# Another order of the first hops in a graph kernel: hop 0 in plain float32 first, biases by fp32r products, fewer small transfers

**Trace summary.** The page is one execution under the profiler, slowest core; times in us unless marked ns, Lnnn a source line. Parts: engine busy times, 40 slices in busy tenths (PEclk is TensorE's granted clock), DMA queues, the critical chain, the costliest instruction groups (busy, mean ns, idle before and its releaser), DMA issues.

```text
span 272.1 us, 6029 instructions
## 1 busy us (share of the span) xinstructions
PE 266.3 (98%) x1887; PEld 246.6 (91%) x1887; DVE 216.8 (80%) x615; ACT 191.6 (70%) x437; POOL 190.3 (70%) x412
## 2 busy tenths in 40 slices
PE   8999999999999999999999999999999999999992
PEld 3899999999999999999999999999999999999991
DVE  0677788888898888889888888988888888788994
ACT  2688677776667777666777766677766677767874
POOL 2567547788777777877778787777887777657533
PEclk9999999999999999999999999999999999999998
DMA  7858245749584378545764448844883347922214
GB/s 222 292 164 135 30 147 125 81 139 150 150 151 145 58 136 140 165 142 155 126 86 123 146 155 143 150 121 79 133 161 99 117 115 87 135 75 77 79 41 154
DMA packets 28758, 34.91 MB, mean 128 GB/s; under 512 B 7091, under 2 KB 16694, under 8 KB 28726
## 3 DMA queue, kind: packets, MB, share of 16 engines
q1 hardware_dynamic: 28016, 34.12, 56.7%
q10 hardware_dynamic: 710, 0.40, 0.5%
HBM read 26.09 MB, written 8.42 MB: 127 GB/s over the span
## 4 chain that ended last, share of the span: by engine, by line
PE 93%; DVE 2%; DMA 1%; POOL 1%; ACT 1%; issue 1%; POOLq 0%; ACTq 0%
PE ps_v L1123 30%; PE ps_y L1123 16%; PE ps_out L1123 14%; PE ps_h L1123 11%; PE ps_agg L1300 10%; PE ps_v L1233 3%; PE ps_v L1237 3%; PE ps_v L1235 3%; PE ps_agg L1123 2%; DMA WY_sb<-Wk_dram 1%; PE ps_y L1151 1%; PE ps_v L1151 1%; POOL rstd L1025 1%; DVE stats L865 0%; DVE y L878 0%
## 5 line engine op out<-in xcount | busy, mean ns | idle before, releaser
L1123 PE MATMUL ps_v<-WX_hi,XT_hi 128*128 128x512 f32 (+1 forms) x128 | 47.7, 373 | 0.0
L1123 PE MATMUL ps_v<-WX_lo,XT_hi 128*128 128x512 f32 (+1 forms) x128 | 47.4, 371 | 0.0
L1123 PE MATMUL ps_v<-WX_hi,XT_lo 128*128 128x512 f32 (+1 forms) x128 | 47.4, 371 | 0.0
L1040 POOL TENSOR_TENSOR XT_lo<-xt,XT_hi 128x512 fp32r<-128x512 f32 x32 | 41.3, 1293 | 5.4 <-DVE WX_lo L964 2.7
L1052 POOL TENSOR_TENSOR alpha<-exps,adjs 128x256 f32<-128x256 f32 x31 | 22.9, 740 | 30.3 <-ACT exps L477 30.0
L1056 POOL TENSOR_TENSOR alpha_lo<-alpha,alpha_hi 128x256 fp32r<-128x256 f32 x31 | 22.8, 734 | 18.4 <-ACT alpha_hi L486 18.4
L509 ACT ACTIVATE y<-res,offset,rstd 128x256 f32<-128x256 f32 x62 | 33.6, 590 | 0.8 <-POOL offset L1016 0.8
L1123 PE MATMUL ps_y<-WY_hi,XT_hi 128*128 128x258 f32 x112 | 34.1, 304 | 0.0
L1300 PEld LDWEIGHTS ps_agg<-adjs,y 128*128 128x128 f32 x248 | 32.0, 191 | 2.3
L1300 PE MATMUL ps_agg<-adjs,y 128*128 128x128 f32 x248 | 32.7, 275 | 0.0
L502 ACT ACTIVATE V_hi<-ps_v 128x512 fp32r<-128x512 f32 x32 | 19.1, 597 | 19.1 <-PE ps_v L1123 18.9
(11 more groups left out here) (177 smaller groups left out, 838.7 us busy)
## 6 DMA issues: line engine op xcount, KB each, us to landing
xt<-xt_dram SPq DMA_DIRECT2D x32, 256.0 KB, 5.3
nodes<-nodes_dram SPq DMA_DIRECT2D x32, 256.0 KB, 5.4
out_dram<-out_sb SPq DMA_DIRECT2D x30, 256.0 KB, 5.0
adjs<-adjs_dram SPq DMA_DIRECT2D x32, 128.0 KB, 5.3
spread<-si_rows_dram SPq DMA_DIRECT2D x29, 128.0 KB, 4.7
W_sb<-Wk_dram SPq DMA_DIRECT2D x2, 256.0 KB, 3.9
si_rows_dram<-scores SPq DMA_DIRECT2D x29, 1.0 KB, 3.6
WY_sb<-Wk_dram ACTq DMA_DIRECT2D x1, 256.0 KB, 4.1
```

The lines of the kernel that those rows point to most:

```text
L1040: pool.tensor_tensor(XT_lo[k % 7][:].rearrange("p c b i -> p (c b i)"), xt_sb[k % 4][:], XT_hi[k % 7][:].rearrange("p c b i -> p (c b i)") ...
L1123: last = pe.matmul(to, a, b, start=start and n == 0, stop=stop and n == 2, skip_group_check=True)
```

**Old kernel.**

| | before |
|---|---|
| time, median of 3 runs | 273.52 us (273.09 to 273.78) |
| the profiled execution: its own time, its span | 273.95 us, 272.1 us |
| TensorE matmul (PE), busy | 266.3 us, 98% of the span |
| TensorE weight load (PEld), busy | 246.6 us, 91% |
| VectorE (DVE) | 216.8 us, 80% |
| ScalarE (ACT) | 191.6 us, 70% |
| GpSimd (POOL) | 190.3 us, 70% |
| chain that ended last, by engine | PE 93%, DVE 2%, DMA 1%, POOL 1%, ACT 1% |
| mean granted clock of TensorE | 0.995 |

**Task.**

```python
def L0(X, A, Wv, bv, aw, ab, Wk, bk):
    Xw = X @ Wv + bv
    sj, si = Xw @ aw[:d, 0], Xw @ aw[d:, 0]
    e = leaky_relu(sj[:, None, :] + si[:, :, None] + ab[0], 0.2)
    alpha = A * exp(e)
    transition = alpha / (sum(alpha, -1, keepdims=True) + 1e-12)
    H, Xk = 0, X
    for k in range(3):
        H = H + Xk @ Wk[k] + bk[k]
        Xk = einsum('bij,bjd->bid', transition, Xk)
    return relu(H)

def L1(x, adj, w):
    return einsum('bno,of->bnf', einsum('bnm,bmf->bnf', adj, x), w)

x = layernorm(x + L0(x, adj, ...))
x = layernorm(x + L1(x, adj, w))
```

**Patch.** Hop 0 of pair 0 becomes the plain float32 product and moves to the front of TensorE's program; hops 2 and 1 of pair 0 become three-term products, and its scores come from hop 2, as with all later pairs. Warm-up products go from 9 to 8. ScalarE's queue brings W0 instead of W2; SyncE issues X0, Wv, W2, W1 and X1 without a wait. The attention's vectors, bv and ab travel as four columns behind the transposed Wv. ScalarE splits W2 (VectorE did) and runs one Exp at the start; the bias rows are split and summed by two fp32r products. Exponentials and alpha of pair 0 are kept in PSUM. The load of w, some later steps of single engines and the order of two steps at the end are moved.

```diff
@@ buffers
-        W1_sb = sb("W1_sb", [P, C, D + 2])
-        WY_sb = sb("WY_sb", [P, C, D + 2])
-        WvT_sb = sb("WvT_sb", [P, C, D])
+        W1_sb = sb("W1_sb", [P, C, D])
+        WY_sb = sb("WY_sb", [P, C, D])
+        WvT_sb = sb("WvT_sb", [P, C, D + 4])
-        vectors_sb = sb("vectors_sb", [P, C, 3])
-        ab_col = sb("ab_col", [P, 1])
-        ones = sb("ones", [HOPS, P])
+        ones = sb("ones", [HOPS, P], F32R)
+        bk_hi, bk_lo = sb("bk_hi", [HOPS, D], F32R), sb("bk_lo", [HOPS, D], F32R)
+        first_exps = ps_out[:, 1].rearrange("p (b i) -> p b i", b=PER)
+        first_alphas = ps_out[:, 0].rearrange("p (b i) -> p b i", b=PER)
@@ SyncE
                 if k == 4:
-                    sp.wait_ge(v1_done, 1)
+                    sp.wait_ge(h_done, 1)
...
             load_xt(0)
-            sp.dma_start(WvT_sb[:], WvT.rearrange("(c p) n -> p c n", p=P)).then_inc(WvT_loaded, DMA)
+            sp.dma_start(WvT_sb[:].rearrange("p c n -> p (c n)"), WvT).then_inc(WvT_loaded, DMA)
+            load_Wk(2)
             load_Wk(1)
-            sp.wait_ge(xt_loaded[0], DMA)
-            load_Wk(0)
             load_xt(1)
+            sp.wait_ge(Wk_loaded[0], DMA)
+            load_adjs(0)
             sp.wait_ge(Wk_loaded[2], DMA)
-            load_adjs(0)
-            sp.wait_ge(Wk_loaded[1], DMA)
             load_xt(2)
             load_xt(3)
             sp.wait_ge(xt_loaded[1], DMA)
             load_adjs(1)
-            sp.dma_start(w_sb[:], w.rearrange("(c p) n -> p c n", p=P)).then_inc(w_loaded, DMA)
+            load_xt(4)
             load_adjs(2)
             load_nodes(0)
@@ ScalarE
-            act.dma_start(WY_sb[:, :, 0:D], Wk[2].rearrange("(c p) n -> p c n", p=P)).then_inc(Wk_loaded[2], DMA)
-            act.dma_start(vectors_sb[:].rearrange("p c n -> p (c n)"), vectors).then_inc(vectors_loaded, DMA)
+            act.dma_start(W0_sb[:], Wk[0].rearrange("(c p) n -> p c n", p=P)).then_inc(Wk_loaded[0], DMA)
+            act.activation(exps[:, 0, 0:1], one, ACT.Exp)
             act.dma_start(bk_sb[:], bk).then_inc(bk_loaded, DMA)
-            act.dma_start(ab_col[:], ab.partition_broadcast(P)).then_inc(ab_loaded, DMA)
+            def wy_hi():
+                act.wait_ge(Wk_loaded[2], DMA)
+                act.activation(WY_hi[:, :, 0:D], WY_sb[:], ACT.Copy).then_inc(WY_hi_ready, 1)
...
             xt_hi(0)
             wx_hi(0)
+            wy_hi()
+            wx_hi(1)
+            bk_hi_of()
+            xt_hi(1)
+            xt_hi(2)
+            scores_of(0)
             v2_hi(0)
-            xt_hi(1)
-            first_scores()
-            xt_hi(2)
             leaky_of(0)
             exponentials(0)
             xt_hi(3)
             alpha_hi_of(0)
-            second_v2_hi(0)
-            wx_hi(1)
-            act.wait_ge(second_v2_lo_half_ready, 1)
             scores_of(1)
-            second_v2_hi(1)
+            v2_hi(1)
+            xt_hi(4)
...
             last_std2_of(0)
+            last_std2_of(1)
             late_normalise_from_psum(0)
-            last_std2_of(1)
             late_normalise_from_psum(1)
@@ VectorE
+            dve.wait_ge(WY_hi_ready, 1)
+            dve.tensor_tensor(WY_lo[:, :, 0:D], WY_sb[:], WY_hi[:, :, 0:D].bitcast(F32), ALU.subtract)
             dve.wait_ge(u_done, 1)
-            dve.tensor_copy(W1_sb[:, :, D:D + 2], ps_u).then_inc(u_ready, 1)
-            dve.tensor_copy(WY_sb[:, :, D:D + 2], ps_u).then_inc(u_ready, 1)
...
+            dve.tensor_copy(WY_hi[:, :, D:D + 2], ps_u).then_inc(u_ready, 1)
+            dve.wait_ge(u_ready, 1)
+            dve.tensor_tensor(WY_lo[:, :, D:D + 2], ps_u, WY_hi[:, :, D:D + 2].bitcast(F32),
+                              ALU.subtract).then_inc(WY_ready, 1)
+            dve.wait_ge(WX_hi_ready[1], 1)
+            dve.tensor_tensor(WX_lo[:, :, 0], W1_sb[:], WX_hi[:, :, 0].bitcast(F32), ALU.subtract).then_inc(WX_ready[1], 1)
...
+            bk_lo_of()
             shift_of_scores()
+            first_hop0_low()
+            first_hop1(0)
             v2_lo(0)
+            first_alpha()
+            first_hop1(1)
+            first_alpha_lo()
             bias_of_hops()
-            first_hop1()
-            first_alpha()
-            first_hop0()
-            first_alpha_lo()
-            second_v2_lo(0)
...
-            second_v2_lo(1)
+            v2_lo(1)
             inverse(0)
             first_v()
+            first_hop0()
             v1_lo(0)
             v2_lo(2)
@@ TensorE
+            def first_hop0(b):
+                pe.wait_ge(xt_loaded[0], DMA)
+                pe.wait_ge(Wk_loaded[0], DMA)
                 X = xt_sb[0][:].rearrange("p (c b i) -> p c b i", c=C, b=PER)
                 for c in range(C):
+                    last = pe.matmul(ps_h[:, b], X[:, c, b], W0_sb[:, c], start=b == 0 and c == 0, stop=c == C - 1,
                                      skip_group_check=True)
...
             def first_hop1(b):
-                pe.wait_ge(Wk_loaded[1], DMA)
-                pe.wait_ge(u_ready, 1)
-                last = first_product(ps_v[:, b, 0:D + 2], W1_sb, b)
+                pe.wait_ge(WX_ready[1], 1)
+                for c in range(C):
+                    last = product(ps_v[:, b, 0:D], (XT_hi[0][:, c, b], XT_lo[0][:, c, b]),
+                                   (WX_hi[:, c, 0], WX_lo[:, c, 0]), c == 0, c == C - 1)
+                last.then_inc(first_half_done if b == 0 else v1_done, 1)
...
             def sum_of_biases():
                 pe.wait_ge(ones_ready, 1)
-                pe.wait_ge(bk_loaded, DMA)
-                pe.matmul(ps_bias, ones[:], bk_sb[:], start=True, stop=True,
+                pe.wait_ge(bk_ready, 1)
+                pe.wait_ge(v2_lo_ready, 1)
+                pe.matmul(ps_bias, ones[:], bk_hi[:], start=True, stop=False, skip_group_check=True)
+                pe.matmul(ps_bias, ones[:], bk_lo[:], start=False, stop=True,
                           skip_group_check=True).then_inc(bias_done, 1)
...
-            keep_warm(ps_v[:, 0], 9)
-            first_hop2(0)
+            keep_warm(ps_v[:, 0], 8)
+            first_hop0(0)
             score_weights()
-            first_hop2(1)
+            first_hop0(1)
+            score_shift()
+            hop2_and_scores(0)
             first_hop1(0)
-            score_shift()
-            first_hop1(1)
-            sum_of_biases()
             pe.wait_ge(identity_ready, 1)
             spread_scores(0)
-            hop0(0)
+            first_hop1(1)
             hop2_and_scores(1)
+            sum_of_biases()
             pe.wait_ge(ones_columns_ready, 1)
             propagate_v2(0)
             spread_scores(1)
```

More of the change, by code:

```diff
@@ L16, with resnorm_graph_kernel @@
 NORM_EPS = 1e-5
-def resnorm_graph_kernel(nc, xt, adjs, nodes, WvT, vectors, ab, Wk, bk, w, si_rows, out):
+def resnorm_graph_kernel(nc, xt, adjs, nodes, WvT, Wk, bk, w, si_rows, out):
     PAIRS = nodes.shape[0]
@@ L148, in resnorm_graph_kernel @@
         shift_done = sem("shift_done")
+        bk_hi_ready = sem("bk_hi_ready")
+        bk_ready = sem("bk_ready")
         bias_done = sem("bias_done")
@@ L396, in step @@
                     load_adjs(k + 3)
-                if there(k + 9) and k >= -5:
+                if there(k + 9) and k >= -4:
                     load_xt(k + 9)
@@ L400, in step @@
                     load_adjs(4)
+                    sp.dma_start(w_sb[:], w.rearrange("(c p) n -> p c n", p=P)).then_inc(w_loaded, DMA)
                 if there(k - 3):
                     store(k - 3)
-            for k in range(-5, LAST + 2):
+            for k in range(-4, LAST + 2):
                 step(k)
@@ L431, in wx_hi, with bk_hi_of @@
                 act.wait_ge(Wk_loaded[n], DMA)
-                act.activation(WX_hi[:, :, 1 - n], (W0_sb, W1_sb)[n][:, :, 0:D], ACT.Copy).then_inc(WX_hi_ready[n], 1)
+                act.activation(WX_hi[:, :, 1 - n], (W0_sb, W1_sb)[n][:], ACT.Copy).then_inc(WX_hi_ready[n], 1)
+            def bk_hi_of():
+                act.wait_ge(bk_loaded, DMA)
+                act.activation(bk_hi[:], bk_sb[:], ACT.Copy).then_inc(bk_hi_ready, 1)
+            def wy_hi():
+                act.wait_ge(Wk_loaded[2], DMA)
+                act.activation(WY_hi[:, :, 0:D], WY_sb[:], ACT.Copy).then_inc(WY_hi_ready, 1)
             def scores_of(k):
                 act.wait_ge(y_done, k + 1)
+                if k == 0:
+                    act.wait_ge(shift_ready, 1)
                 act.activation(scores[k % 3][:].rearrange("p n b -> p b n"), hop2(k)[:, :, D:D + 2], ACT.Identity,
                                bias=shift[:]).then_inc(scores_ready, 1)
[L439 to L451, removed]
             def v2_hi(k):
@@ L472, in exponentials @@
                 act.wait_ge(leaky_ready, k + 1)
-                if k == 1:
-                    act.wait_ge(first_alpha_ready, 1)
                 if k > 1:
                     act.wait_ge(alpha_ready, k - 1)
-                act.activation(exps[:], leaky[:], ACT.Exp).then_inc(exp_ready, 1)
```

(91 more changed lines are left out.)

34 lines of the change are left out of this document (9 added, 25 removed).

**Effect.** Run time stayed within half a per cent, down by 0.27%.

| | before | after |
|---|---|---|
| time, median of 15 runs | 273.25 us (272.72 to 273.88) | 272.37 us (271.96 to 273.24) |
| ratio, 95% interval | | 0.9973 (0.9965 to 0.9981) |
| the profiled execution: its own time, its span | 273.95 us, 272.1 us | 272.39 us, 270.6 us |

The change is 0.27% faster, 0.74 us by the ratio. The spans of the two profiled executions differ by 1.5 us, twice as much: the trace of before happens to be of a run 0.7 us above its median.

A forecast was written before the change was run, and what follows sets the result against it. TensorE was taken to bound the kernel, busy for 98% of the span. From 273.52 us, 0.45 us for the head and 0.1 us for the end gave about 273.0 us; predicted 272.95 us, range 272.3 to 273.7.

The forecast's parts named there:

- within 0.3%: Whole kernel: the outcome class of a time within 0.3%, chance 0.58, beside 0.35 for faster and 0.07 for slower.
- 0.45 us from the head: TensorE's head: of 0.68 us less work, 0.45 us is kept after a wait of some 0.3 us for alpha_lo.
- Less TensorE work in the head: TensorE ahead of graph pair 1: products fall from 6.77 to 6.09 us, 0.68 us less.
- TensorE waits some 0.3 us for alpha_lo: Head, pair 0: TensorE is out of other work at about 13.7 us, alpha_lo ends at 14.0 us.
- The weights' splits fit ahead of their products: Head: splits of the weights finish before their products, as the transfers queue without a pause; no size given.
- 0.1 us at the end: End: last standard deviation no longer waits behind a 0.56 us normalisation on ScalarE, stores still leave one after another; 0.1 us.
- The shorter warm-up: Head, within the strongest way to slower: it leaves TensorE's first products slow, with late weights or split, for 274.5 us.

**Why the prediction was right in its time and only half right in its parts.**

The time forecast was 272.95 us, in 272.3 to 273.7, with "within 0.3%" the likeliest; measured were 272.37 us and a ratio of 0.9973 (0.9965 to 0.9981). It had 0.45 us from the head and 0.1 us from the end, from a time before of 273.52 us (273.25 us in the fifteen runs). The measured gain of 0.74 us has two parts of about equal size, and one of them was not forecast at all.

The sum is read from two traces whose TensorE rose to its higher level (2.4 GHz) early: that of the changed kernel (own time 272.39 us) and that of the kernel before with the vectors behind Wv and no wait of SyncE for X0, which in timing equals the kernel before (0.9995, interval 0.9985 to 1.0005; own time 273.11 us). propagate_v2(k) and propagate_v1(k) are the two propagations of pair k by alpha; alpha_lo(k) is the low part of its alpha, and the head is the work up to propagate_v2(0).

| chain of waits, start us | before, new transfers | after | ahead |
|---|---|---|---|
| first float32 product | 5.04 | 4.18 | 0.86 |
| propagate_v2(0) | 13.71 | 13.30 | 0.41 |
| propagate_v1(0) | 18.00 | 17.56 | 0.44 |
| aggregate products of pair 30 | 255.75 | 255.00 | 0.75 |
| own time | 273.11 | 272.39 | 0.72 |

1. **Less TensorE work in the head: there is less, but under half of the forecast, and it is not what sets propagate_v2(0) by itself (step 2).** The forecast was 0.68 us less. At the higher level float32 hop 1 takes 0.87 and 0.98 us for two graphs and the three-term one 0.71 and 0.71, and a bias sum of 0.62 us becomes 0.43 us, not 0.24. The three-term hop 2 takes 1.71 us behind its wait, not 1.44 (1.53 and 1.56 us in two traces where it didn't wait). In the pair of traces the head's work is 8.67 us before (13.71 less 5.04) and 8.39 us after (9.12 less the two waits below), 0.28 us less. With hop 1 and the bias sum back in float32 the trace of the changed kernel loses 0.45 us between the scores of pair 0 and pair 30; its ratio was 0.9984 (0.9973 to 0.9995) instead of 0.9973 (0.9965 to 0.9981), some 0.3 us, with intervals that overlap. The Trainium skill, "FP8 and Floating Point Precision", section "TensorE Precision Notes", counts four passes for a true FP32 product. An estimate from that page is 0.43 us for 256 columns at 2.4 GHz; float32 hop 1 agrees with 0.87 us for its two products, against 0.71 us for six fp32r ones.

2. **"TensorE waits some 0.3 us for alpha_lo": right in kind, 0.17 us by the chain; but the kernel before has such a wait too.** Of the signals for which propagate_v2(0) waits, alpha_lo's comes last. Its first product starts 0.25 to 0.27 us behind the end of alpha_lo in seven of the eight traces, the three with the old head among them, and 0.37 us behind it in the one with the float32 products back, where 0.50 us more work made TensorE the later one and the wait vanished. (The profile names no releaser at this place; this is read from the constant distance.) With the old head the wait stands in the first product's length in the chain, about 0.3 us for 0.12. So what brings propagate_v2(0) forward is pair 0's way from its scores to alpha_lo. The timeline of the kernel before with the new transfers, and a row of after:

```profile
9.90 0.26 ACT L436 ACTIVATE scores<-ps_v,shift 128x4 f32<-128x4 f32 x1 [0.85 <-PE ps_v L1144]
...
13.00 0.42 DVE L695 TENSOR_TENSOR alpha_lo<-alpha,alpha_hi 128x256 fp32r<-128x256 f32 x1
```

```profile
9.67 0.26 ACT L445 ACTIVATE scores<-ps_y,shift 128x4 f32<-128x4 f32 x1 [0.20 <-PE ps_y L1107]
```

alpha_lo ends at 13.04 us in after (12.62 and 0.42 us) and at 13.42 us here, 0.38 us sooner: the scores start 0.23 us sooner, and the way from there takes 3.37 us instead of 3.52. The cheaper products keep TensorE from being the later of the two; that without the earlier alpha_lo they would have gained nothing at this place is argued, not run.

3. **"The weights' splits fit ahead of their products": wrong.** W2 landed at 6.2 us, its wide split ended at 7.6 us and that of the score columns at 7.9 us, and TensorE stood for 0.56 us. By the old trace TensorE would have come to hop 2 at 8.8 us (4.94 us, and 2.00, 0.79, 0.97 and 0.12 us of products), so no wait was seen. But that trace had its weights late and its first product at TensorE's lower level (1.2 GHz). In the changed trace it started at 4.18 us and took 1.31 us, so the split, and not TensorE, set 7.93 us. In the four other traces with the new head the split ended at 7.5 to 7.6 us and TensorE waited for it 0.2 us or not at all, so 0.56 us is the size in one run. Of the 0.86 us earlier start and the 0.28 us of work saved, the two waits (0.56 and 0.17 us) took 0.73 us back: 0.41 us is left. That this is near the 0.45 us forecast is two errors that cancel.

4. **Missed: two pauses of TensorE behind the head.** This is the other half of the gain. GpSimd's part of the change, which the diff ahead does not show, makes it (a cut of it):

```diff
@@ GpSimd
-            for k in range(3):
+            for k in range(1, 5):
                 xt_lo(k)
-
-            pool.wait_ge(WX_ready[1], 1)
-            xt_lo(3)
             alphas(1)
             alpha_lo_of(1)
-            xt_lo(4)
...
                     alphas(k + 2)
+                    alpha_lo_of(k + 2)
                     if k == 0:
                         norm1(0)
-                    alpha_lo_of(k + 2)
```

The chain of waits of the kernel before, and under it that of the changed kernel:

```profile
20.25 1.66 PE ps_y L1123 x12
...
24.79 0.96 PE ps_h L1123 x6
25.74 0.03 issue
25.77 0.36 PE ps_v L1233
```

```profile
18.99 1.46 PE ps_y L1107 x12
...
23.33 0.95 PE ps_h L1107 x6
24.28 0.12 PE ps_v L1204
```

Twelve products take 1.66 us in one and 1.46 us in the other, and the first product of propagate_v2(2) 0.36 us in one and 0.12 us in the other. In such a chain a pause need not have a row of its own: it stands in the length of the group or of the first product. What ended them is on GpSimd's timeline of the kernel before:

```profile
15.55 1.30 POOL L1040 TENSOR_TENSOR XT_lo<-xt,XT_hi 128x512 fp32r<-128x512 f32 x1 [2.70 <-DVE WX_lo L964]
...
18.85 1.30 POOL L1040 TENSOR_TENSOR XT_lo<-xt,XT_hi 128x512 fp32r<-128x512 f32 x1
...
24.89 0.74 POOL L1056 TENSOR_TENSOR alpha_lo<-alpha,alpha_hi 128x256 fp32r<-128x256 f32 x1
```

GpSimd stood for 2.70 us behind the low part of W1, then worked the low part of X4 behind alpha_lo(1), until 20.15 us, just when TensorE came to it at about 20.1 us; and it did the four small steps of pair 0's norm ahead of alpha_lo(2), which ended at 25.63 us, just before propagate_v2(2) at 25.77 us. After the change the low part of X4 ends at 15.4 us and alpha_lo(2) at 23.6 us. With these orders put back (not GpSimd's wait for W1), and ScalarE's high half of hop 2 of pair 4 ahead of that of alpha(2) again, the changed kernel lost 0.61 us in the trace and 0.55 us, give or take 0.4, in time (0.9993, interval 0.9981 to 1.0005, instead of 0.9973). That is more than the kernel before had to lose, as the second pause became 0.38 us long and was 0.19 us there. From propagate_v1(0) to propagate_v1(2) the kernel before takes 14.57 us and the changed one 14.20 us, 0.37 us, of which the table has 0.31 us left at pair 30.

5. **"0.1 us at the end": wrong, nothing.** VectorE's last operation starts 0.42 us sooner, but the stores still leave SyncE one behind the other, and the last two begin to leave 12.5 us behind the aggregate products of pair 30 in either order. With the old order back the time was the same (0.9976, interval 0.9963 to 0.9988; this kernel also left out the Exp at the start).

6. **The shorter warm-up: no gain and no loss by itself.** The kernel before with eight products measured 1.0004 (0.9993 to 1.0015).

The main cause of the measured 0.27%, then, is two things of about 0.4 us each. TensorE, busy all the time, is rid of 0.37 us of pauses ahead of hop 2 of pair 4 and of propagate_v2(2), which the order of work on GpSimd made; the order put back shows it (0.55 us lost). And it starts propagate_v2(0) 0.41 us sooner, as pair 0's alpha_lo ends 0.38 us sooner and the cheaper products are done by then; the float32 products put back show their share in the trace (0.45 us lost), while the times only point to it (0.3 us, overlapping intervals). What the sooner first weights are worth by themselves wasn't run.

What stays open: the first weights landed at 4.7 to 4.9 us in three traces with W2 first, and by 4.5 us in five with W0 first, also without the Exp. By one trace each, the Exp is not the reason, nor are the packed vectors together with the wait for X0; which of the rest is, or chance, wasn't tried. Nor is it settled what W2 ahead of Wv is worth (0.9994, interval 0.9979 to 1.0010).

**What to carry to other kernels.**

Where one engine is busy throughout, look beyond its rows of waits for products longer than their like, 1.66 us for twelve beside 1.44: a pause hides there, and the order of work on an engine that is not the bottleneck makes it. Before a trace's head is used to price a change, ask whether its run was a usual one: this one was 0.7 us above its median, and its first product and its landing set the forecast of a wait the wrong way. Where a start follows the end of one operation by the same distance in trace after trace, that operation holds it, even if the profile names none. An earlier step at the end is worth something only if what leaves last, here the queue of stores, waits for it.

**What the runs showed of the hardware.**

TensorE's lower level ends at different times in runs alike: the same float32 product of four records right behind the warm-up took 2.00, 2.03 and 1.10 us in three kernels with the old head, and 1.31, 1.87, 1.10, 1.34 and 1.95 us in five with the new one. In the old head it is on the path: propagate_v2(0) starts at 14.52, 14.46 and 13.71 us. In the new head the split of W2 stands beside it as a floor, and the starts are 13.30, 13.43, 13.00, 13.22 and, with the float32 products put back, 13.83 us; the 13.00 is of the kernel with the later order put back, where W2 landed 0.3 us sooner.

The times fit this. Of 57 runs of the kernel before beside the experiments, the ten with a mean granted clock of 0.995, which the profiled run of 273.95 us also has, took 273.65 us on average, the other 47 took 273.03 us. Of the changed kernel's fifteen runs the two with 0.995 took 271.96 and 273.24 us, its fastest and its slowest. So some 0.1 us of the gain may be that the new head is less exposed to a late rise; that is an estimate from these averages (0.62 us in ten of 57 runs), and not shown.
